# Moving work inside four fixed instruction orders: a sorted expert layer behind an attention layer

**Profiler page.** One profiled execution on the slowest core, in us unless ns is written; L12 is line 12 of the kernel. 1 busy time (PEld: TensorE's weight loads), 2 busy tenths in 40 slices (PEclk: granted clock), 3 DMA queues, 4 the chain that ended last, 5 costly groups with the idle time before them and its releaser, 6 DMA issues.

```text
span 741.7 us, 15269 instructions
## 1 busy us (share of the span) xinstructions
PE 710.1 (96%) x5031; PEld 501.5 (68%) x5031; DVE 555.8 (75%) x2005; ACT 526.2 (71%) x1541; POOL 393.9 (53%) x701
## 2 busy tenths in 40 slices
PE   7999999999999999999999999999999999999890
PEld 5676676767666676667667676667666676668570
DVE  4877758886788758885788758875888858886863
ACT  5788858887688858886688858886788758874440
POOL 5776635555264624554354624554354624574775
PEclk9999999999999999999999999999999999999996
DMA  9994000000000000000000000000000052034611
GB/s 326 347 336 149 2 1 1 2 8 8 1 1 1 16 1 1 3 8 8 2 1 1 16 1 1 1 8 9 0 2 2 16 157 74 1 106 117 180 52 33
DMA packets 23534, 37.10 MB, mean 50 GB/s; under 512 B 2693, under 2 KB 14481, under 8 KB 23456
## 3 DMA queue, kind: packets, MB, share of 16 engines
q1 hardware_dynamic: 21152, 32.17, 14.1%
q0 software_dynamic: 2016, 3.69, 1.5%
q10 hardware_dynamic: 288, 0.26, 0.1%
HBM read 14.99 MB, written 21.58 MB: 49 GB/s over the span
## 4 chain that ended last, share of the span: by engine, by line
PE 90%; DVE 3%; POOL 2%; issue 2%; ACT 2%; DMA 1%; POOLq 0%; ACTq 0%
PE bank L593 21%; PE bank L600 20%; PE bank L608 19%; PE bank L569 10%; PE bank L571 8%; PE bank L570 8%; POOL out L546 2%; PE bank L823 1%; PE bank L624 1%; DMA wk_raw<-in_wkT 1%; POOL rstd L540 1%; PE bank L801 1%; PE bank L842 1%; ACT probs L908 0%; DVE bank L1068 0%
## 5 line engine op out<-in xcount | busy, mean ns | idle before, releaser
L480 POOL TENSOR_SCALAR probs<-probs,rsums 128x512 f32<-128x512 f32 (+3 forms) x512 | 267.1, 539 | 311.8 <-DVE rsums L1074 311.1
L908 ACT ACTIVATE probs<-bank,negmax 128x512 f32<-128x512 f32 (+3 forms) x512 | 268.1, 527 | 35.3 <-DVE negmax L1068 35.1
L1068 DVE CUSTOM_DVE_ANT_0 bank<-bank,mask 128x512 f32<-128x512 f32 (+3 forms) x512 | 245.8, 501 | 35.6 <-PE bank L593 35.6
L1082 DVE COPY pT<-bank 128x512 f32<-128x512 f32 (+1 forms) x192 | 123.4, 643 | 74.1 <-PE bank L600 74.1
L600 PE MATMUL bank<-ident,probs 128*128 128x128 f32 x1280 | 175.0, 275 | 1.5 <-ACT pT L914 1.5
L600 PEld LDWEIGHTS bank<-ident,probs 128*128 128x128 f32 x1280 | 146.1, 141 | 35.8 <-DVE pT L1082 13.5
L608 PE MATMUL bank<-pT,v_sb 128*64 128x512 f32 (+3 forms) x1024 | 151.9, 439 | 0.0
L608 PEld LDWEIGHTS bank<-pT,v_sb 128*64 128x64 f32 x1024 | 67.8, 136 | 73.3 <-issue 59.4
L914 ACT ACTIVATE pT<-bank 128x512 f32<-128x512 f32 (+2 forms) x192 | 94.1, 490 | 31.8 <-PE bank L600 28.3
L908 ACT ACTIVATION_READ_ACCUMULATOR probs<-bank,negmax 128x1 f32 x512 | 104.9, 205 | 0.0
L593 PE MATMUL bank<-k_hi,q_lo 64*128 64x512 f32 (+3 forms) x512 | 99.1, 384 | 1.5 <-DVE k_lo L1078 1.5
(11 more groups left out here) (180 smaller groups left out, 955.2 us busy)
## 6 DMA issues: line engine op xcount, KB each, us to landing
sorted_rows<-fill SPq DMA_DIRECT2D x1, 16770.0 KB, 56.0
w_tile<-in_experts SPq DMA_DIRECT2D x35, 192.5 KB, 2.4
xs<-sorted_rows SPq DMA_DIRECT2D x35, 64.5 KB, 2.0
xT<-in_xT SPq DMA_DIRECT2D x1, 1792.0 KB, 10.4
w_all<-in_experts SPq DMA_DIRECT2D x1, 1540.0 KB, 8.0
out<-out_sb,xs POOLq DMA_INDIRECT x35
wv_raw<-in_wvT SPq DMA_DIRECT2D x1, 512.0 KB, 4.8
wo_raw<-in_wo SPq DMA_DIRECT2D x1, 512.0 KB, 11.8
```

The costliest lines, as they stand in the source:

```text
L480: pool.tensor_scalar(rows, rows, rsums[:, par, i, h:h + 1], 1.0, ALU.mult, ALU.mult).then_inc(normed, 1)
L908: act.activation(probs[:, par, h, rows_of(i)], scores_at(g, i, h), ACT.Exp, scale=-1.0, bias=negmax[:, par, i, h:h + 1], accum_out=sums[:, ...
L1068: dve.tensor_tensor_reduce(out=s, in0=s, in1=mask[:, S - w:S], scale=-1.0, scalar=-MASKED, op0=ALU.add, op1=ALU.min, accum_out=negmax[:, p ...
L1082: dve.tensor_copy(dst, src).then_inc(t_dve, 1)
```

**Timings so far.**

| | before |
|---|---|
| time, median of 3 runs (lowest, highest) | 742.64 us (742.63, 747.99) |
| profiled execution: time / span | 743.46 us / 741.7 us |
| TensorE matmul busy | 710.1 us (96%) |
| VectorE busy | 555.8 us (75%) |
| ScalarE busy | 526.2 us (71%) |
| GpSimd busy | 393.9 us (53%) |
| TensorE clock granted, mean of the span | 0.988 |
| chain that ended last | TensorE 90%, VectorE 3%, GpSimd 2%, issue 2%, ScalarE 2%, DMA 1% |

**Task.**

```python
x = layernorm(x + attention(x, w_q, w_k, w_v, w_o))        # x: (8, 512, 128), 16 heads of 64
logits = xf @ Wg + bg                                      # xf: x as 4096 rows
idx = argmax(softmax(logits))                              # one of 8 experts for each row
h = gelu(einsum('th,ehi->tei', xf, W1) + b1)
y = einsum('tei,eih->teh', h, W2) + b2
out = layernorm(x + y[row, idx[row]])
```

**Change tried.** TensorE: in each beat of the last loop `second_layer(n - 1)` stands first, where it stood behind the transposes and the two experts' first layers. VectorE: the second call of `find_rows` leaves the last sequence's step 6 and stands behind the attention, ahead of the last `tiles_1`, which itself now stands behind `add_bias(0)`; `finish_rows(0)` stands ahead of `split_o` and `add_bias(1)`, and `finish_rows(3)` ahead of the two masks. ScalarE: in the first step the four copies of values out of PSUM stand later (two behind the exponentials of tile 2, two at the end).

```diff
 # TensorE
             for n in range(5, GROUPS + 1):
                 e = 2 * (n - 4)
+                second_layer(n - 1)
                 if n < GROUPS:
                     transpose_rows(n)
                 if e < E:
                     all_first(e)
                     all_first(e + 1)
-                second_layer(n - 1)
-                if e < E:
                     spread(e)
                     spread(e + 1)
 # ScalarE
                 if not finishes_batch:
                     exps(g, p, 3, 1)
-                if g == 0:
-                    first_values(0)
-                    first_values(1)
                 if before:
                     tiles_0(g - 1)
                 exps(g, p, 2, 0)
...
                 exps(g, p, 2, 1)
                 if g == 0:
-                    first_values(2)
+                    first_values(0)
+                    first_values(1)
                 exps(g, p, 1, 0)
                 exps(g, p, 0, 0)
...
                 exps(g, p, 0, 1)
                 if g == 0:
+                    first_values(2)
                     first_values(3)
 # VectorE
-                    if p == places_at(b) + 2:
-                        find_rows(b - B + 2)
+                    if p == places_at(b) + 2 and b == B - 2:
+                        find_rows(0)
...
             tiles_3(last_g)
             tiles_2(last_g)
-            tiles_1(last_g)
...
             add_bias(0)
+            find_rows(1)
+            tiles_1(last_g)
             second_stats(0)
+            finish_rows(0)
             split_o(last_g, PAIRS - 1)
             add_bias(1)
-            finish_rows(0)
             second_stats(1)
...
             add_bias(4)
+            finish_rows(3)
             mask_all(0)
             mask_all(1)
-            finish_rows(3)
```

**Effect.** New time over old: 0.9967, so close to no change.

| | before | after |
|---|---|---|
| median, 17 executions each | 743.05 us (742.15 to 747.99) | 740.93 us (739.50 to 743.17) |
| ratio to before, 95% interval | | 0.9967 (0.9956 to 0.9977) |
| profiled execution: time / span | 743.46 / 741.7 us | 739.50 / 737.7 us |
| mean granted clock of TensorE in it | 0.988 | 0.990 |

By the ratio the kernel is faster by 2.4 us (0.0033 x 743), with 1.7 to 3.3 us as the interval. The two profiled executions differ by more, 4.0 us. The difference of those two has to be taken apart before it is believed.

A forecast was written before the change was run, and what follows sets the result against it. Bounds: TensorE in the attention, VectorE's late table holding it up in the last steps, GpSimd's sends behind 690 us. Minus 1.5, plus 0.1, minus 2.2, plus 0.8 made about minus 2.8 us: 739.8 us, range 737.5 to 742.2 us.

The forecast's parts named there:

- the tail: Behind 690 us, where GpSimd sends rows out one after another: two waits shrink, minus 0.9 and minus 1.3 us, together minus 2.2 us.
- The table moved out of the attention: Last attention steps: VectorE's 2.3 us of work leaves, so TensorE's 1.52 us idle wait was to vanish, minus 1.5 us.
- a late copy: Behind the attention: the last copy of transposes is pushed back by the moved VectorE work, plus 0.1 us.
- The first: GpSimd's sends: finishing rows ahead of the masks was to close the 1.18 us wait for finished rows, minus 0.9 us.
- The second: GpSimd's sends: waits of 1.18 and 1.27 us, where 0.3 us is normal, were to close by reordering.
- The copies in the first step: First step: moved back, they lengthen ScalarE's queue, TensorE waits for the last at 20.27 us, plus 0.8 us carried to the end.

**Why the forecast of 739.8 us held, and where its terms were off.**

The forecast was a small gain, 742.6 to 739.8 us, in three terms. The sign, the size (2.8 us against 2.4 us by the ratio, interval 1.7 to 3.3 us) and the three places were right. Two steps of its argument for the tail were wrong, and each term was somewhat large. The main cause of the gain: the second layer's products now stand first in each round of TensorE's last loop, and a block of small VectorE work has left the attention. With the two moves of the tail made alone the kernel took 741.45 us (ratio 0.9976, 0.9961 to 0.9992), with that block moved alone 742.20 us (0.9979, 0.9964 to 0.9994).

**The table moved out of the attention (the second `find_rows`, which works out the rows and the expert of each later tile): forecast -1.5 us plus 0.1 us for a late copy, measured -1.14 us and nothing.** Its ten small instructions on VectorE, 2.3 us in a row, had held up a chain of masks, exponentials and a copy until TensorE idled 1.52 us. With this move made alone TensorE idles 0.30 us there, which is its own issue and couldn't be won. Behind the attention the table runs in time that VectorE spent waiting for the first second layer.

**The tail: forecast -2.2 us, measured -1.75 us where TensorE's clock falls and -1.0 us where it doesn't.** That GpSimd's row of 35 sends sets the end was right: with the second layer first its waits for data are nearly gone, and its last send comes sooner. The 1.75 us are for falls that come at about the same place; with the table moved alone and a fall 1.2 us sooner the old order took 47.41 in place of 47.85 us, which would leave 1.3 us. Two steps of the argument failed.

The first: 0.9 us, the larger part of GpSimd's wait of 1.18 us for the finished rows of group 3, were to be won by finishing these rows ahead of the masks. With that undone alone, in an execution with a fall of the clock, GpSimd waits 1.15 us for those rows again, yet its stretch up to the last send takes 46.07 us, as with it (46.01 and 46.10 us). It moves a wait and closes none. What closes them is that the second layer of each beat no longer stands behind a transpose and two experts' products on TensorE: VectorE gets its input about 2 us sooner, and every later variance is there when GpSimd wants it. With the second layer put back alone GpSimd waited 2.17 and 1.29 us for variances, though in an execution whose clock was low for longer, and the kernel took 743.01 us, against 741.17 us with the finish put back, timed on the same chip.

The second: GpSimd's waits of 1.18 us (rows of group 3) and 1.27 us (variance of group 5) were read as a property of the order alone. They needed a fall of the clock as well. In the trace of before TensorE's granted clock was 0.50, the lower of its two levels (1.2 in place of 2.4 GHz), for 3.4 us from 692.8 us on, after 1.98 us in which TensorE had stood idle. Four products took 3.58 us where they take 1.88 us at full clock, and masks and beats came 1.7 us late. With eight idle products put into that hole and the order of before, the profiled execution kept its clock, both waits were gone, and the last send came 1.76 us sooner; with the table moved alone, the old order of the tail and a fall of 3.4 us, they were 0.82 and 1.28 us. What the change wins at full clock, 1.0 us, has another source in part: the power on GpSimd for group 4 took 1.57 us in the old order and 1.06 us in the new, where VectorE's sum of rows and bias, two tensors in SBUF, no longer begins just ahead of it. The Trainium skill, "SBUF — State Buffer", section "SBUF: two separate sides", says that VectorE with two SBUF inputs and a GpSimd instruction that reads SBUF lock one pair of ports against each other, and that the one that starts first keeps it for its whole instruction. The traces agree: the sum, of 0.68 us, began 0.01 us ahead of the long power, and 0.44 us behind the start of the short one. Other powers in the traces lie between: where the sum began 0.18, 0.31 and 0.50 us ahead, they took 1.41, 1.28 and 1.08 us, so that the send behind the power began 1.79 us after the sum in all four cases. No run here moved that sum alone, but its start sets what such a power costs. The other half of the 1.0 us lies in the sends (27.7 against 27.4 us for 27 of them) and in the gaps between them (8.1 against 7.9 us).

So, by one profiled execution for most of these figures, the new order does two things: it is 1.0 us shorter at full clock, and a fall of the clock costs it 0.9 us (46.0 against 45.1 us) where it cost the old order 1.8 us (47.85 against 46.09 us).

**The copies in the first step: forecast +0.8 us, measured +0.5 us.** Moved back, they left ScalarE idle while it waited for the keys' projection, and TensorE waited 0.79 us for the last of them, not 0.32 us. With the copies put back alone, all of the attention ran 0.55 us sooner, which shows that the loss was real and was carried along. The medians didn't show it (ratio to before 0.9968 against 0.9967), as their intervals of 0.002 are wider than the 0.0007 it is worth.

**The sum.** Start +0.5, table -1.14 and tail -1.75 us make -2.4 us with a fall of the clock, and -1.6 us without one; the ratio says -2.4 us (-1.7 to -3.3). The 4.0 us between the two profiled executions hold 0.9 us more for a fall that came in before and not in after, and 0.5 us for the drift over the attention, whose cause is open; 0.2 us are left over. The -1.6 us isn't borne out by the times: the 10 of 17 executions of after with a mean granted clock of 0.989 or more have a median of 740.1 us, the 9 of 35 such ones of before, timed in another set, 742.4 us, which is 2.3 us apart. They were also more frequent after (10 of 17 against 11 of 54 of before in all; 9 of 12 with the tail's moves alone, 6 of 12 with the table alone). Whether the change makes the fall rarer, which would be a part of its gain that no term of the forecast has, stays open. The forecast took the waits of one execution for those of all; that the sum came out near is in part chance, since the tail was too large by 0.45 us even with the fall and the table by 0.3 us, and the loss at the start was too large by 0.3 us the other way.

**What to carry to other kernels.**

Where one engine's queue of equal work sets the end, its waits are most of what reordering can win (here the rest was a power that took 1.57 us beside another engine's work and 1.06 us without); but a wait that is closed at one place may come up at the next, so sum over the stretch to the last item and don't count waits. Put the producer whose result passes through the most engines first in each round, ahead of work with slack. And before waits of a microsecond are read as a property of an order, look at the granted clock in that stretch: one fall can make them.

**What the runs showed of the hardware.**

- The clock's fall behind the same 1.98 us of idle time came in some executions and not in others. Seven profiled executions have that hole unfilled: in five the clock was at half for about 3.4 us, in one for 6.8 us, in one (after) not at all. The Trainium skill, "TensorE: Matmul & The Clock Gate", section "What's actually happening", says that what the clock gate watches runs freely and doesn't start anew with the kernel; that the same code at the same place is hit or spared fits with it, but no run here shows it to be the reason.
- The times vary with it. Of 54 executions of the kernel before that were timed with the experiments, the 11 with a mean granted clock of 0.989 or more took 741.6 to 742.9 us, and the 15 at 0.984 or 0.985 took 744.7 to 745.5 us. The mean clock tells this fall only roughly: profiled executions with one of 3.4 us had 0.987 to 0.989, that of after without it 0.990. The median of the same kernel was 743.40 us in one set and 744.91 us in the other, so ratios were taken within a set only.
- The same 626 us of attention took 626.18 us in two profiled executions (after, and after with the copies put back) and 626.64 to 626.68 us in the six others, two of which have the same attention code as after. The difference is spread over all steps; GpSimd's normalising took 265.6 us in all in the shorter ones and 266.2 us in the two longer ones of the same code. Why is open.
